# Moving the last ranks, counts and scatter of a routed FFN into the attention stage

**Profiler page.** The page is one execution under the profiler, slowest core; times in us unless marked ns, Lnnn a source line. Parts: engine busy times, 40 slices in busy tenths (PEclk is TensorE's granted clock), DMA queues, the critical chain, the costliest instruction groups (busy, mean ns, idle before and its releaser), DMA issues. The chain is left out here.

```text
span 813.6 us, 14658 instructions
## 1 busy us (share of the span) xinstructions
PE 737.9 (91%) x4969; PEld 651.2 (80%) x4969; DVE 506.5 (62%) x1231; ACT 358.2 (44%) x681; POOL 212.1 (26%) x217
## 2 busy tenths in 40 slices
PE   5978899998998999999999998887897899999998
PEld 1757888887897897897897887786797799999765
DVE  3779667658856746756756756637553454554766
ACT  3654356454464354445445443334442444343311
POOL 1233025125116215315314420012010101350520
PEclk9999999999999999999999998999998999999879
DMA  7645357457537617717726714755366777440233
GB/s 293 234 95 166 105 142 234 144 139 220 186 97 237 210 56 221 237 67 205 231 99 188 215 52 121 226 224 207 105 224 229 267 253 261 130 122 26 86 123 116
DMA packets 77359, 138.18 MB, mean 170 GB/s; under 512 B 11729, under 2 KB 47978, under 8 KB 74354
## 3 DMA queue, kind: packets, MB, share of 16 engines
q1 hardware_dynamic: 59346, 95.18, 37.2%
q0 software_dynamic: 6096, 28.32, 10.4%
q10 hardware_dynamic: 11856, 13.90, 6.1%
HBM read 62.37 MB, written 49.82 MB: 138 GB/s over the span
## 5 line engine op out<-in xcount | busy, mean ns | idle before, releaser
L1096 PE MATMUL ps_pv<-v_rows,att 128*128 128x96 f32 x1024 | 133.8, 275 | 6.8 <-ACT att L626 5.6
L1096 PEld LDWEIGHTS ps_pv<-v_rows,att 128*128 128x128 f32 x1024 | 126.8, 194 | 8.8 <-issue 6.2
L626 ACT ACTIVATE att<-ps_a 128x512 f32<-128x512 f32 x128 | 76.3, 596 | 110.2 <-PE ps_a L1076 110.0
L858 DVE TENSOR_REDUCE rowmax<-ps_s 128x2 f32<-128x512 f32 x128 | 88.3, 691 | 58.6 <-PE ps_s L1048 57.5
L525 POOL TENSOR_TENSOR passage<-half_src,passage 128x512 fp32r<-128x512 f32 x44 | 56.6, 1293 | 165.0 <-ACT passage L632 165.0
L988 PE MATMUL ps_mm<-early,xt_or_ght 128*128 128x512 f32 x172 | 75.8, 441 | 10.9 <-ACT qkraw L592 4.2
L1506 DVE CAST hid_hi<-hid_f 128x256 fp32r<-128x256 f32 x118 | 36.2, 306 | 73.8 <-ACT hid_f L1434 72.9
L1076 PE MATMUL ps_a<-stacks 100*128 100x256 f32 x256 | 59.7, 315 | 13.5 <-issue 6.9
L990 PE MATMUL ps_mm<-early,xt_or_ght 128*128 128x512 f32 x172 | 68.4, 398 | 0.0
L989 PE MATMUL ps_mm<-early,xt_or_ght 128*128 128x512 f32 x172 | 68.4, 397 | 0.0
L169 POOL DMA_INDIRECT slots_scratch<-gh_tok,slot_idx x32 | 31.7, 989 | 140.5 <-DVE slot_idx L161 133.2
(11 more groups left out here) (361 smaller groups left out, 1840.4 us busy)
## 6 DMA issues: line engine op xcount, KB each, us to landing
split_scratch<-passage SPq DMA_DIRECT2D x44, 512.0 KB, 3.4
stacks<-group_T SPq DMA_DIRECT2D x256, 64.0 KB, 2.1
half_src<-in_e_w SPq DMA_DIRECT2D x40, 256.0 KB, 4.0
ring_late<-split_scratch POOLq DMA_DIRECT2D x9, 1024.0 KB, 5.5
stacks<-group_T ACTq DMA_DIRECT2D x128, 64.0 KB, 2.2
early<-split_scratch POOLq DMA_DIRECT2D x7, 1024.0 KB, 5.1
y_scratch<-bias_out SPq DMA_DIRECT2D x5, 1280.0 KB
early<-split_scratch SPq DMA_DIRECT2D x6, 1024.0 KB, 13.1
```

The lines of the kernel that those rows point to most:

```text
L626: act.activation(att[:, h % 4, :], b_a[h % 2][:], ACT.Exp).then_inc(a_exp, 1)
L858: dve.tensor_reduce(rowmax[:, (h // HG) % 2, :, h % HG], b_s[h % 2][:].rearrange("p (t k) -> p t k", t=TB), AX.X, ALU.max).then_inc(v_max, 1)
L1096: mm = pe.matmul(b_pv[:, o:o + PVW], att[:, h % 4, k * SEQ + t * P:k * SEQ + (t + 1) * P], v_rows[:, k, h * VW:h * VW + PVW], start=k == 0 ...
```

**Starting point.**

| what | value |
|---|---|
| median of three runs | 806.14 us |
| the profiled execution's own time | 815.38 us |
| its span in the trace | 813.6 us |
| granted TensorE clock, mean | 0.973 |
| TensorE busy | 737.9 us (91%) |
| VectorE busy | 506.5 us (62%) |
| ScalarE busy | 358.2 us (44%) |
| GpSimd busy | 212.1 us (26%) |
| mean of one 128x512 subtraction on GpSimd (L525) | 1293 ns |

**Task.**

```python
scale, shift = jnp.split(emb @ W_emb + b_emb, 2, axis=-1)
xn = _rms_norm(x, g_norm) * (1.0 + scale) + shift
...                                   # q, k, v; softmax attention gives o
y = o + o @ W_out
h = y @ down_w + down_b
logits = y @ router_w + router_b - COST_LAMBDA * cost
topv, topi = jax.lax.top_k(jax.nn.softmax(logits, axis=-1), 2)
gate = jax.nn.softmax(topv, axis=-1)
for k in range(2):
    mask = jax.nn.one_hot(topi[..., k], E)
    acc = sum over e of _gelu(_gelu(h * mask[..., e:e+1]) @ w1 + b1) @ w2 + b2
    out = out + acc * gate[..., k:k+1]
out = out + 0.1 * (_gelu(_gelu(h) @ shared_w1 + shared_b1) @ shared_w2 + shared_b2)
out = out @ up_w + up_b + (_gelu(y) @ core_w + core_b)
return x + out
```

**Modification.** The ranks, the placement and the counts of the last sequence are made in the attention stage: TensorE issues the small matmuls between `gh_T` and `core(b, 1)`, into the bank `b_pv`, VectorE places after the low part of the transposed gelu, and GpSimd scatters at the end of its attention program. In the expert stage ScalarE makes the high part of the first four shared units and GpSimd the low part, each in place of VectorE. ScalarE's two exponentials of the gates stand after the gelus and high parts of unit 1; before, they were first. VectorE does tile numbers, probabilities, gates and rows one after another.

```diff
@@ attention stage, GpSimd, after its loop
                     if b >= 1:
                         scatter(pool, b - 1)
+                scatter(pool, NB - 1)
@@ attention stage, VectorE, last operations of a sequence
                             dve.tensor_tensor(half_split[:, 1, :], b_a[0][:], half_split[:, 0, :].bitcast(F32),
                                               ALU.subtract).then_inc(v_ghT, 1)
+                            if b == NB - 1:
+                                dve.wait_ge(e_count, 1)
+                                place(dve, b, b_pv)
+                                dve.tensor_copy(counts[:], b_pv[:, COUNT_AT:COUNT_AT + E]).then_inc(v_count, 1)
@@ attention stage, TensorE
                     core(b, 0)
                     gh_T(b)
+                    if b == NB - 1:
+                        ranks(pe, b, b_pv)
+                        pe.matmul(b_pv[:, COUNT_AT:COUNT_AT + E], ones[:], chosen_sum[:, TB, :], start=True, stop=True).then_inc(e_count, 1)
                     core(b, 1)
@@ expert stage, GpSimd
-                scatter(pool, NB - 1)
+                for n in range(FRONT * HB):
+                    pool.wait_ge(v_hhi, n + 1)
+                    u, hb = n // HB, n % HB
+                    pool.tensor_tensor(hid[1][:, u % 2, hb, :], hid_f[:, u % 2, hb, :], hid[0][:, u % 2, hb, :].bitcast(F32),
+                                       ALU.subtract).then_inc(v_hlo, 1)
@@ expert stage, ScalarE
-                act.wait_ge(v_gate, 1)
-                act.activation(ex[:], ex[:], ACT.Exp).then_inc(a_gate, 1)
-                act.wait_ge(v_gate, 2)
-                act.activation(zz[:, 2, :], zz[:, 2, :], ACT.Exp).then_inc(a_gate, 1)
-                act.activation(table_of[:], ident[0:1, 0:1], ACT.Gelu).then_inc(a_table, 1)
+                def gate_exps():
+                    ...
                 for u in range(FRONT + 1):
                     if u < FRONT:
                         for hb in range(HB):
                             act.wait_ge(e_h, u * HB + hb + 1)
                             gelu(h_bank[u % 2][hb], u, hb, sb1_col[:, hb:hb + 1]).then_inc(a_gelu, 1)
+                        for hb in range(HB):
+                            act.wait_ge(a_gelu, u * HB + hb + 1)
+                            act.activation(hid[0][:, u % 2, hb, :], hid_f[:, u % 2, hb, :], ACT.Copy).then_inc(v_hhi, 1)
+                    if u == 1:
+                        gate_exps()
@@ expert stage, VectorE
-                logits_down()
-                place(dve, NB - 1, rank_bank)
-                dve.wait_ge(e_count, 1)
-                dve.tensor_copy(counts[:], count_bank[:, 0:E]).then_inc(v_count, 1)
                 dve.wait_ge(v_count, 1)
                 step(dve.tensor_tensor(row_f[:, 0, :], region0[:], counts[:], ALU.add))
                 dve.tensor_copy(route_i[:, 1, 0:E], row_f[:, 0, :]).then_inc(v_rows, 1)
-                probabilities()
+                logits_down()
 ...
                 tiles()
+                probabilities()
+                gates()
+                route()
                 first = []
-                for u in range(FRONT):
-                    for hb in range(HB):
-                        split_hid(u, hb, u * HB + hb + 1, 1)
-                    if u == 0:
-                        gates()
-                    if u == 1:
-                        route()
@@ expert stage, TensorE
-                ranks(pe, NB - 1, rank_bank)
-                pe.matmul(count_bank[:, 0:E], ones[:], chosen_sum[:, TB, :], start=True, stop=True).then_inc(e_count, 1)
                 pe.wait_ge(d_ws, 16)
 ...
                         pe.wait_ge(a_y, 2 * (u - 1))
-                    elif u == 1:
-                        pe.wait_ge(v_count, 1)
```

More of the change, by code:

```diff
@@ L283, in adaln_moe_program @@
             e_down, v_h, a_gh, v_logits = sem("e_down"), sem("v_h"), sem("a_gh"), sem("v_logits")
-            d_yzero = sem("d_yzero")
+            d_yzero, e_count, v_count = sem("d_yzero"), sem("e_count"), sem("v_count")
             e_core, v_core, e_ghT, a_ghT, v_ghT = sem("e_core"), sem("v_core"), sem("e_ghT"), sem("a_ghT"), sem("v_ghT")
@@ L327, in adaln_moe_program @@
             NPART = len(parts)
+            COUNT_AT = 2 * TB * E
             T_STEPS = tuple(HG * (g - 1) for g in range(2, NG))
@@ L1289, in adaln_moe_program @@
             d_up, d_corr, a_expert = sem("d_up"), sem("d_corr"), sem("a_expert")
-            e_count, v_count = sem("e_count"), sem("v_count")
             e_gxT, v_gxT, e_corr, v_sum = sem("e_gxT"), sem("v_gxT"), sem("e_corr"), sem("v_sum")
@@ L1297, in adaln_moe_program @@
             x_bank = bank["a1"]
-            rank_bank, count_bank = y_bank[1]
             H0, Y0, PER_TILE = FRONT * HB, FRONT * 2, MAXB * HB
@@ L1434, in gelu @@
                     return act.activation(hid_f[:, k % 2, hb, :], bank_[:, 0:ST], ACT.Gelu, bias=bias)
-                act.wait_ge(v_gate, 1)
-                act.activation(ex[:], ex[:], ACT.Exp).then_inc(a_gate, 1)
-                act.wait_ge(v_gate, 2)
-                act.activation(zz[:, 2, :], zz[:, 2, :], ACT.Exp).then_inc(a_gate, 1)
-                act.activation(table_of[:], ident[0:1, 0:1], ACT.Gelu).then_inc(a_table, 1)
+                def gate_exps():
+                    act.wait_ge(v_gate, 1)
+                    act.activation(ex[:], ex[:], ACT.Exp).then_inc(a_gate, 1)
+                    act.wait_ge(v_gate, 2)
+                    act.activation(zz[:, 2, :], zz[:, 2, :], ACT.Exp).then_inc(a_gate, 1)
+                    act.activation(table_of[:], ident[0:1, 0:1], ACT.Gelu).then_inc(a_table, 1)
                 act.wait_ge(d_misc, 16 * MISC)
```

**Forecast.** The prediction took small dependent work, done one after another on VectorE, to bound the kernel where the change acts. Plus 4.3 us for the late opening, minus 0 to 1, made about plus 4: 810 us, range 804 to 815.

**Outcome.** Change in run time: +1.2%.

The changed kernel takes 820.32 us (median of four runs, 816.97 to 824.58) against 807.75 us for the kernel before (median of four). The ratio is 1.0122, with a 95% interval of 1.0079 to 1.0164. It is slower, and the time lies above the forecast range of 804 to 815. The profiled execution after took 818.74 us, with a span of 817.0 us and a mean granted clock of 0.971. The spans of the two profiles (813.6 and 817.0) differ less than the medians do, because the profiled execution of before, 815.38 us, was a long one; a second trace of the kernel before stands among the experiments.

A forecast was written before the change was run, and what follows sets the result against it.

The forecast's parts named there:

- GpSimd the last engine at the border: Entry to the expert stage: the moved scatter ends GpSimd's work near 558.4, making it last to arrive, after VectorE's addition before.
- The size of the delay: Border before the expert stage: opening near 559.1, 4.3 us later, because GpSimd's scatter issues no longer run beneath the routing.
- The four issues at 1.28 us each: End of GpSimd's attention program: the scatter's four issues follow from near 553.4, so GpSimd ends near 558.4.
- Two small terms: Around the moved scatter: 0.8 us of release before its first issue, and 0.7 us from GpSimd's end to the opening.
- the expert stage keep its length or shrink by up to 1 us: Expert stage: the earlier first output is lost again in unit 1, so the sum takes off only 0 to 1 us.
- first output 2.5 us earlier: Start of the expert stage: ScalarE gelus at once and GpSimd delivers the low part some 4 us in, 2.5 us gained.
- closed for 5.04 us by the two exponentials and their table loads: ScalarE in unit 1: closed about 4.9 us by two exponentials, 1.28 us table loads and about 1.5 us waiting on VectorE.
- not near 11: ScalarE in the expert stage: its closed time ends near 11 us, with gelus and high copies of units 2 and 3 following.
- the last shared output: Shared expert, after units 2 and 3: its last output would end near 17.3 us into the stage, against 17.5 before.
- may cost some granted clock: TensorE at the late border: it idles through the delay, which may lower its clock; no size was given.
- The sum: Whole kernel: plus 4.3 for the late opening, minus 0 to 1 in the stage, about plus 4 us, giving 810 us.
- strongest way to a faster kernel: Expert stage shrinks 5 us if exponentials hide, opening only 3 us late: near 804 us; chance of over 1% faster 0.08.

**Why the prediction was wrong.**

The forecast was about 4 us more, 810 us with a range of 804 to 815; measured were 820.32 us. The main cause of the slowdown is that the expert stage opens 6.0 us later. All engines enter it together, and with the last scatter at the end of GpSimd's attention program its four issues are the last thing before the border; TensorE idles 7.66 us there instead of 1.69. With the scatter alone moved back to the start of the expert stage, the rest of the change kept, the kernel took 1.0032 times the kernel before (0.9996 to 1.0069), where the whole change took 1.0122 and, measured again on another occasion, 1.0153. The kernel before with nothing added but products on GpSimd that open the stage 6.45 us later took 1.0083 (1.0035 to 1.0131). The second part is TensorE's clock: with TensorE kept at products of no use through the late border, the whole change took 1.0065 instead of 1.0153 on the same chip, though the border was as late.

1. **The forecast said that the scatter, hidden beneath the routing before, would make GpSimd the last engine at the border: right.**

2. **The size of the delay: 4.3 us forecast, 6.0 measured.** The four issues at 1.28 us each were right (552.48 to 556.32 is three steps). Two small terms were mis-sized. From the written slots to the first issue it took 1.57 us (550.91 to 552.48), where the same step had taken 0.8 us before the change, as the forecast assumed:

```profile
556.05 0.17 DVE L161 CAST slot_idx<-slotf 128x4 uint32<-128x4 f32 x1
557.02 0.99 POOL L169 DMA_INDIRECT slots_scratch<-gh_tok,slot_idx  x1 [1.53 <-DVE slot_idx L161]
```

No run shows why. And from GpSimd's last issue to the opening it took 1.87 us, where the forecast had added 0.7, less even than the 0.9 us by which the stage opened after VectorE's last operation before. Together they are 1.9 us; other terms gave back 0.2.

3. **The forecast had the expert stage keep its length or shrink by up to 1 us, with its first output 2.5 us earlier: both missed by about 1 us.** A unit here is one sequence in the shared expert, and its hidden products are the first of its two layers. The first output started 5.3 us into the stage instead of 6.6, only 1.4 us earlier. The first expert tile, with which the stage goes over from the shared expert to the routed ones, stands 21.99 and 22.23 us into the stage in two traces of the change, and 21.35 and 21.60 in two of the kernel before. ScalarE was closed for 5.04 us by the two exponentials and their table loads, as forecast (4.9). But it was open again 11.6 us into the stage, not near 11, and the last shared output ended at 18.4 us. The forecast had it near 17.3, against 17.5 before; but 17.5 is where its last product starts, and its end before stands at 17.8 (572.52), so the growth is 0.6 us. The two rows of the trace of before:

```profile
556.54 2.76 PE L1643 MATMUL ps_t<-xt_or_ght,early 128*128 128x256 f32 x12
572.24 0.28 PE L1650 MATMUL ps_a<-early,hid_lo 128*128 128x256 f32 x1
```

In the change ScalarE can close only after its gelus of unit 1, whose hidden products ended at 5.4 us, because nearly all the hidden products of units 0 and 1 ran at 1.2 GHz. In the kernel before some of them did too (the first row), but ScalarE was then still closed by the exponentials, which stood first. With the border filled the products ran at 2.4 GHz, ScalarE closed 4.4 us into the stage (563.15) instead of 6.6, and the tile came at 19.87 us; its first table load there:

```profile
567.57 1.28 ACT L1454 ACT_TABLE_LOAD   x1
```

So behind a late border the new split is a gain of about 1.6 us against 21.48, the mean of the two traces before, if TensorE is at full clock, and the half clock takes more than that back. How much of the 1.6 is itself clock is not separated, as both traces of before have 3.4 us at the lower level in this part of the stage.

4. **The forecast said that TensorE's idle time "may cost some granted clock", and put it into the sum as nothing.** This is the step that failed, the largest of the three. Filling the idle border alone took 5.2 us off the mean (820.90 to 815.66 us; the size is loose, as the intervals of the two ratios touch), and 2.1 to 2.4 us of them are seen at the first tile. Around the opening TensorE spends 10.2 us at 1.2 GHz where it spent 3.4. The Trainium skill, "TensorE: Matmul & The Clock Gate", Part 1, says that an idle array is put back to half its clock and that activity releases it; the trace agrees, with 0.50 in the first 5.9 us of the stage after 7.67 us without a product, and 1.00 in the same stretch where the idle time was filled. The mean clock of the runs also fell: 0.968 against 0.977 for the kernel before on the same chip. With two levels, that is 6.4% of the time at the lower one against 4.7%, about 15 us more by the unrounded means (0.9678 and 0.9766). Some 7 us of it lie around the opening; the other 8 us would lie elsewhere and be worth up to 4 us, but that is a difference of means, and no trace shows where they are.

5. **The sum.** 6.0 us of opening and 0.6 us in the first part of the stage are seen in the traces; with up to 4 us of clock elsewhere they make up to 10.6 us. The means of the runs on one chip differ by 10.45 us (820.90 and 810.45), and the ratio of 1.0153 would be 12.4. With the border filled the terms are 6.0 minus 1.6, that is 4.4 us, and both the means and the ratio of 1.0065 say 5.2 to 5.3. Against the forecast's plus 4, about 1.7 us of the miss are the delay, about 1 us is the first part of the stage, and nearly 4 us are not located.

6. **The forecast's strongest way to a faster kernel, an expert stage shorter by 5 us behind a delay of only 3, did not come.** The delay was 6.0 us, and even with the border filled the first part of the stage was only 1.6 us shorter, since ScalarE was closed for 5 us there as well.

What stays open is whether and how the idle border lowers the clock later on. Three kernels with an idle late border had mean clocks of 0.968 to 0.973, and those without one, or with it filled, 0.976 to 0.977, so the tie is measured. But the 6.5 to 7 us around the opening are about half of that difference in the whole change, and all of it in the kernel with nothing added but products on GpSimd (0.9729 against 0.9768 is 6.6 us). Behind the first tile the traces of the two kinds have the same clocks, 0.95 to 0.98, and low stretches fall in different places from one execution to the next; no run shows a path from the border to one of them. Nor was a variant tried in which GpSimd's issues end earlier.

**What to carry to other kernels.**

Before work is moved ahead of a point where all engines meet, look at which engine is last there and at what the moved work's own engine still has to do: queue issues that cost nothing beneath another engine's chain cost their whole length in front of the border. Price the border from the end of the engine that will be last, not from the one that was last, and price the idle time of TensorE twice, as waiting and as matmuls at half clock after it. Before a wait is blamed on slow products, look whether the engine behind them was ready to take them: the same hidden products at half clock moved the first tile by over 2 us where ScalarE waited for them, and by nothing where ScalarE was still busy. Where executions of the same code differ by 1%, take a second trace before reading a difference of spans.

**What the hardware showed that was not expected.**

- The distance from the last operation of the engine that was last to the opening of the next stage was not the same: 0.92 us after VectorE (553.84 to 554.76), 1.87 us after GpSimd's indirect issues, and 2.8 us after six 128x512 products on GpSimd (561.99 to 564.79).
- Two executions of one program at mean clocks of 0.973 and 0.985 had spans of 813.6 and 804.3 us. On one chip 25 runs of the kernel before went from 805.64 to 818.94 us.
- With products whose results nobody uses the changed kernel had the lower median: 816.55 us with 26 of them in the idle border, 822.48 us without, side by side.
